# High and low parts of the feed-forward weight's seven operands: made in the projections and kept in DRAM, instead of at the change of stages

## The diff under test

The four sums and the split of all seven operands move into projection quads 3 to 6. A quad now has four rounds: in each, four 128x128 blocks of the weight are loaded (slots 0, 3, 6, 9), four sums of 128x128 are made on DVE, one ACT instruction makes the high part of all seven (128x896) and one DVE instruction the low part (slots 1, 4, 7, 10), and both parts are stored in DRAM (slots 2, 5, 8, 11). There are 16 rounds on one set of tiles; a round's load waits for the store of the one before. At the end of attention the two parts of each operand are loaded straight into their places (2 MB for an operand, before 1 MB), and no weight is split there. The freed slots of ACT, DVE and POOL get the first pair's statistics, transposes, the split of the adapter matrix and the first operand sum earlier. The diff, without the removed helpers and semaphores:

```diff
@@ Memory
-        self.w_op, self.w_full = [], []
+        self.w_op = []
         for o, at in zip(PRODUCTS, (92, 156, 108, 172, 124, 140, 60)):
             self.w_op.append([home(f"w_op{o}_{t}", [P, KC // 2, HALF], F32R, (at + 8 * i) * KB)
                               for i, t in enumerate(("hi", "lo"))])
-            self.w_full.append(home(f"w_full{o}", [P, KC // 2, HALF], F32, (at + 8) * KB))
-        self.w_block = {block: home(f"w_block{block[0]}{block[1]}", [P, HALF], F32, at * KB)
-                        for block, at in (((0, 1), 156), ((0, 0), 158), ((1, 1), 160), ((1, 0), 162))}
+        self.w_seven = home("w_seven", [P, len(PRODUCTS), P], F32, 156 * KB)
+        self.w_seven_hi, self.w_seven_lo = (home(f"w_seven_{t}", [P, len(PRODUCTS), P], F32R, at * KB)
+                                            for t, at in (("hi", 160), ("lo", 156)))
-        for o, at in zip(PRODUCTS, (0, 76, 4, 84, 196, 80, 192)):
+        for o, at in zip(PRODUCTS, (0, 196, 4, 84, 76, 80, 192)):
...
-        self.w_sums = {o: nc.dram_tensor(f"w_sum{o}", (P, KC // 2, HALF), F32).ap() for o in WF_SUMS}
+        self.w_dram = [nc.dram_tensor(f"w_op_{t}", (P, len(PRODUCTS), KC // 2, HALF), F32).ap() for t in ("hi", "lo")]
@@ schedule
+WF_BLOCKS = {A11: (0, 0), A12: (1, 0), S4: (1, 1), S1: (0, 1)}
+WF_SUMS = {S3: (S4, S1), S1: (S1, A11), S2: (S3, A11), A22: (A12, S2)}
+ROUNDS_LOADED, ROUNDS_MADE, ROUNDS_STORED = (0, 3, 6, 9), (1, 4, 7, 10), (2, 5, 8, 11)
+def wf_round(i, s, slots):
+    if i.const() and BLOCKS_FROM <= i.n < BLOCKS_FROM + 4 and s in slots:
+        return 4 * (i.n - BLOCKS_FROM) + slots.index(s)
+    return None
@@ sync_program
     def load_blocks(r):
-        for n, (k, h) in enumerate(((1, 1), (0, 1), (0, 0), (1, 0))):
-            for o in WF_SUMS:
-                if SUM_HOME[o] == (k, h):
-                    need(sp, g.wf_sum_stored[WF_SUMS.index(o)], r * DMA)
-            sp.dma_start(m.w_block[k, h][:, :],
-                         wf_v[:, 4 * k + r, h * HALF:(h + 1) * HALF]).then_inc(g.block_loaded[n], DMA)
-    def store_sums(r):
-        for n, o in enumerate(WF_SUMS):
-            sp.wait_ge(g.wf_sum, 4 * r + n + 1)
-            sp.dma_start(m.w_sums[o][:, r, :], m.w_block[SUM_HOME[o]][:, :]).then_inc(g.wf_sum_stored[n], DMA)
+        k, c = divmod(r, 4)
+        need(sp, g.wf_stored, 2 * r * DMA)
+        for o, (kb, nb) in WF_BLOCKS.items():
+            at = nb * HALF + c * P
+            sp.dma_start(m.w_seven[:, o, :], wf_v[:, 4 * kb + k, at:at + P]).then_inc(g.blocks_loaded, DMA)
+    def store_parts(r):
+        k, c = divmod(r, 4)
+        dst = [m.w_dram[t][:, :, k, c * P:(c + 1) * P] for t in range(2)]
+        sp.wait_ge(g.wf_lo, r + 1)
+        for t, part in enumerate((m.w_seven_hi, m.w_seven_lo)):
+            sp.dma_start(dst[t], part[:, :, :].bitcast(F32)).then_inc(g.wf_stored, DMA)
     def load_wf(o):
-        for h in range(2):
-            if o in WF_SUMS:
-                src = m.w_sums[o][:, 2 * h:2 * h + 2, :]
-            else:
-                k, n = WF_BLOCK[o][0] * KC // 2 + 2 * h, WF_BLOCK[o][1] * HALF
-                src = wf_v[:, k:k + 2, n:n + HALF]
-            sp.dma_start(wf_piece(m, o, h)[2], src).then_inc(g.wf_loaded[2 * o + h], DMA)
+        for t in range(2):
+            sp.dma_start(m.w_op[o][t][:, :, :].bitcast(F32), m.w_dram[t][:, o]).then_inc(g.wf_loaded[2 * o + t], DMA)
     def projection(i, s):
...
-        if i.const() and BLOCKS_FROM <= i.n < BLOCKS_FROM + 4:
-            if s == BLOCKS_LOADED:
-                load_blocks(i.n - BLOCKS_FROM)
-            if s == SUMS_STORED:
-                store_sums(i.n - BLOCKS_FROM)
+        if (r := wf_round(i, s, ROUNDS_STORED)) is not None:
+            store_parts(r)
+        if (r := wf_round(i, s, ROUNDS_LOADED)) is not None:
+            load_blocks(r)
     def load_x1(i, k):
...
         if i.at(0):
-            sp.wait_ge(g.scored, (BATCHES - 1 + k) * UNITS)
+            if k == 0:
+                sp.wait_ge(g.scored, (BATCHES - 1) * UNITS)
             sp.wait_ge(g.x1_stored[k], DMA)
     def attention(a):
...
         if a.at(BATCHES - 1):
+            load_x1(Step(0), 0)
+            load_x1(Step(0), 1)
             load_wf(A12)
-            load_x1(Step(0), 0)
             load_wf(S1)
-            load_x1(Step(0), 1)
+            sp.wait_ge(g.scored, BATCHES * UNITS)
             load_wf(S4)
@@ tensor_program
-            if a.at(BATCHES) and s in (5, 7):
-                turn_x2(Step(0), (s - 5) // 2)
+            if a.at(BATCHES) and s in (4, 6):
+                turn_x2(Step(0), s // 2 - 2)
     def product(i, o):
...
-            if i.at(0) and r % (2 * TERMS) == 0:
-                pe.wait_ge(*wf_low(g.wf_lo, o, k // 2))
+            if i.at(0) and r == 0:
+                for t in range(2):
+                    pe.wait_ge(g.wf_loaded[2 * o + t], DMA)
@@ scalar_program
+    def parts_high(r):
+        act.wait_ge(g.wf_sum, 4 * r + 4)
+        nc.scalar.activation(m.w_seven_hi[:, :, :], m.w_seven[:, :, :], ACT.Copy).then_inc(g.wf_hi, 1)
     def projection(i, s):
...
+        if (r := wf_round(i, s, ROUNDS_MADE)) is not None:
+            parts_high(r)
     def attention(a):
...
             if a.at(BATCHES):
-                if s in (1, 2):
-                    split_wf(A11, s - 1)
-                if s in (3, 4, 5):
-                    for h in range(2):
-                        split_wf((S1, A12, S4)[s - 3], h)
-                if s >= 6:
-                    turned_x2(Step(0), s - 6)
+                if s == 1:
+                    act.wait_ge(g.lb_loaded, 3 * DMA)
+                    nc.scalar.activation(m.lb_hi[:, :], m.lb_raw[:, :], ACT.Copy).then_inc(g.lb_hi, 1)
+                if s in (4, 6):
+                    turned_x2(Step(0), s // 2 - 2)
@@ vector_program
+    def wf_sums(r):
+        dve.wait_ge(g.blocks_loaded, 4 * (r + 1) * DMA)
+        for n, (o, (a, b)) in enumerate(WF_SUMS.items()):
+            if n >= 2:
+                dve.wait_ge(g.wf_sum, 4 * r + (1 if o == S2 else 3))
+            nc.vector.tensor_tensor(m.w_seven[:, o, :], m.w_seven[:, a, :], m.w_seven[:, b, :],
+                                    ALU.add if o == S2 else ALU.subtract).then_inc(g.wf_sum, 1)
+    def parts_low(r):
+        dve.wait_ge(g.wf_hi, r + 1)
+        dve.wait_ge(g.wf_sum, 4 * r + 4)
+        nc.vector.tensor_tensor(m.w_seven_lo[:, :, :], m.w_seven[:, :, :], m.w_seven_hi[:, :, :],
+                                ALU.subtract).then_inc(g.wf_lo, 1)
     def projection(i, s):
...
-        if i.const() and BLOCKS_FROM <= i.n < BLOCKS_FROM + 4 and s in SUMS_MADE:
-            wf_sum(i.n - BLOCKS_FROM, WF_SUMS[SUMS_MADE.index(s)])
+        if (r := wf_round(i, s, ROUNDS_MADE)) is not None:
+            wf_sums(r)
+            parts_low(r)
     def attention(a):
...
             if a.at(BATCHES):
-                if s in (1, 4):
-                    row_stats2(Step(0), s // 4)
-                    before_norm(Step(0), s // 4)
-                    norm(Step(0), s // 4)
-                if s in (2, 3):
-                    split_wf(A11, s - 2)
-                if s == 4:
-                    split_wf(S1, 0)
+                if s in (1, 2):
+                    row_stats2(Step(0), s - 1)
+                    before_norm(Step(0), s - 1)
+                    norm(Step(0), s - 1)
+                if s == 3:
+                    dve.wait_ge(g.lb_hi, 1)
+                    nc.vector.tensor_tensor(m.lb_lo[:, :], m.lb_raw[:, :], m.lb_hi[:, :], ALU.subtract).then_inc(g.lb_lo, 1)
                 if s == 5:
-                    split_wf(A12, 0)
-                if s == 7:
                     a_low(Step(0), A11)
                     a_low(Step(0), A12)
-                    attended(Step(BATCHES - 1), 1)
     def feed_forward(i):
         if i.at(0):
             a_low(i, A22)
-            for o in (S1, S2, S4):
-                sum_low(i, o)
-            split_wf(S4, 0)
-            dve.wait_ge(g.lb_hi, 1)
-            nc.vector.tensor_tensor(m.lb_lo[:, :], m.lb_raw[:, :], m.lb_hi[:, :], ALU.subtract).then_inc(g.lb_lo, 1)
+            sum_low(i, S1)
+            attended(Step(BATCHES - 1), 1)
+            sum_low(i, S2)
+            sum_low(i, S4)
@@ gpsimd_program
             if a.at(BATCHES):
-                if s in (3, 5):
-                    split_wf((S1, A12)[s // 2 - 1])
-                if s in (1, 4):
-                    inverse_std2(Step(0), s // 4)
-                if s == 6:
-                    split_wf(S4)
+                if s in (1, 2):
+                    inverse_std2(Step(0), s - 1)
+                if s == 7:
+                    operand_sum(Step(0), S1)
     def feed_forward(i):
         if i.at(0):
-            for o in SUMS:
+            pool.wait_ge(g.o_done, BATCHES * 2)
+            for o in (S2, S4, S3):
                 operand_sum(i, o)
```

(39 more changed lines are left out.)

## What the kernel has to compute

```python
def reference(x, ctx_4096, g_xattn, g_ffn, ...):          # x, ctx: (32, 128, 1024) fp32
    q, k, v = layernorm(x) @ Wq + bq, ctx @ Wk + bk, ctx @ Wv + bv   # 32 query heads, 8 key/value heads of 32
    x = x + tanh(g_xattn) * (softmax(q k^T / sqrt(32)) v @ Wo + bo)
    h = layernorm(x)
    lo = (h @ A[adapter]^T) @ B[adapter]^T                # rank 16, adapter chosen by batch, none for the first ones
    return x + tanh(g_ffn) * (h @ weight^T + bias + lo)   # weight (1024, 1024)
```

## Where the time went without the edit

| | |
|---|---|
| median of 3 runs | 1649.0 us (1648.87 to 1649.79) |
| span of the profiled execution | 1649.1 us |
| PE busy | 1604.1 us (97%) |
| DVE, ACT, POOL busy | 1034.0, 760.6, 761.1 us (63%, 46%, 46%) |
| share of the 16 DMA engines, whole span | 55.7%, 158 GB/s |
| granted TensorE clock, all 40 slices of the page | 9 (90% or more) |

### Its profile

How to read it: one execution, slowest core, us unless ns; L and a number is a source line. 1 busy time by engine, 2 the same in 40 slices (tenths; PEclk the granted TensorE clock), 3 DMA queues, 4 the chain that set the end, 5 groups by cost and what they waited for, 6 DMA issues and landing times.

```text
span 1649.1 us, 29337 instructions
## 1 busy us (share of the span) xinstructions
PE 1604.1 (97%) x9056; PEld 1297.7 (79%) x9056; DVE 1034.0 (63%) x1886; ACT 760.6 (46%) x2653; POOL 761.1 (46%) x601
## 2 busy tenths in 40 slices
PE   6999999999999999999999999999988999999998
PEld 5888888888888767777777777777766878778777
DVE  7454355466454466666666666666677676676664
ACT  4212222222123667777777777777762333323332
POOL 5303113023031455555555555555557657667575
PEclk9999999999999999999999999999999999999999
DMA  8767768878797675555555555555641222122121
GB/s 291 205 194 186 201 191 222 249 211 237 216 226 212 166 193 153 153 153 153 153 153 153 153 153 153 153 153 153 199 162 58 78 76 102 55 98 87 66 102 51
DMA packets 206549, 260.47 MB, mean 158 GB/s; under 512 B 18241, under 2 KB 159169, under 8 KB 206498
## 3 DMA queue, kind: packets, MB, share of 16 engines
q1 hardware_dynamic: 206498, 259.81, 55.7%
HBM read 175.85 MB, written 83.91 MB: 158 GB/s over the span
## 4 chain that ended last, share of the span: by engine, by line
PE 78%; POOL 7%; DVE 7%; issue 5%; ACT 1%; DMA 1%; POOLq 0%; DVEq 0%; SPq 0%; ACTq 0%
PE bank L706 31%; PE bank L765 21%; PE bank L730 7%; PE bank L844 7%; PE bank L719 6%; PE bank L746 4%; POOL x L1631 3%; POOL a_full L1617 3%; DVE a_op_lo L1403 2%; DVE stats L1370 1%; PE bank L801 1%; DVE parts L1412 1%; PE bank L860 1%; DMA cT_raw<-in_ctx 1%; POOL w_op_lo L1537 0%
## 5 line engine op out<-in xcount | busy, mean ns | idle before, releaser
L978 ACT ACTIVATE probs<-bank,neg_max 128x128 f32<-128x128 f32 x1024 | 361.9, 365 | 182.8 <-DVE neg_max L1284 182.8
L1564 POOL TENSOR_TENSOR probs<-probs,inv_sum 128x512 f32<-128x512 f32 x256 | 266.2, 1040 | 375.0 <-DVE inv_sum L1290 375.0
L1281 DVE TENSOR_REDUCE row_max<-bank 128x4 f32<-128x512 f32 x256 | 175.8, 687 | 107.3 <-PE bank L719 107.3
L978 ACT ACTIVATION_READ_ACCUMULATOR probs<-bank,neg_max 128x1 f32 x1024 | 207.8, 203 | 0.0
L1631 POOL TENSOR_TENSOR x<-x,parts 128x512 f32<-128x512 f32 x128 | 176.5, 1400 | 58.1 <-ACT parts L1061 51.9
L706 PE MATMUL bank<-xT_hi,wq_hi 128*128 128x512 f32 x512 | 200.5, 392 | 0.0
L706 PE MATMUL bank<-xT_lo,wq_hi 128*128 128x512 f32 x512 | 199.6, 390 | 0.0
L706 PE MATMUL bank<-xT_hi,wq_lo 128*128 128x512 f32 x512 | 199.3, 389 | 0.0
L730 PEld LDWEIGHTS bank<-ident,probs 128*128 128x128 f32 x1024 | 120.3, 140 | 82.9 <-issue 33.0
L844 PE MATMUL bank<-w_op_hi,a_op_hi 128*128 128x512 f32 x448 | 181.1, 404 | 3.5 <-POOL w_op_lo L1537 2.7
L844 PE MATMUL bank<-w_op_lo,a_op_hi 128*128 128x512 f32 x448 | 176.2, 393 | 0.0
(11 more groups left out here) (120 smaller groups left out, 3482.5 us busy)
## 6 DMA issues: line engine op xcount, KB each, us to landing
q_stack<-queries SPq DMA_DIRECT2D x96, 512.0 KB, 6.8
cT_raw<-in_ctx SPq DMA_DIRECT2D x32, 512.0 KB, 6.4
x_nat<-in_x SPq DMA_DIRECT2D x32, 512.0 KB, 6.6
queries<-ring_hi SPq DMA_DIRECT2D x64, 256.0 KB, 3.0
queries<-ring_lo SPq DMA_DIRECT2D x64, 256.0 KB, 3.8
x_in<-in_x SPq DMA_DIRECT2D x32, 512.0 KB, 8.8
attended<-x_out SPq DMA_DIRECT2D x32, 512.0 KB, 8.1
x<-attended SPq DMA_DIRECT2D x32, 512.0 KB, 3.8
```

The costliest lines, as they stand in the source:

```text
L978: ins = nc.scalar.activation(m.probs[s % 4][:, j, :], m.score_ps[s % 2][:, j * P:(j + 1) * P], ACT.Exp, bias=m.neg_max[:, s, j:j + 1], sca ...
L1281: nc.vector.tensor_reduce(m.row_max[:, s, :], m.score_ps[s % 2][:, :].rearrange("p (g k) -> p g k", g=GROUPS), AX_X, ALU.max).then_inc(g.r ...
L1564: nc.gpsimd.tensor_tensor(m.probs[s % 4][:, :, :], m.probs[s % 4][:, :, :], m.inv_sum[:, s, :].unsqueeze(2).broadcast_to([P, GROUPS, P]), ...
```

## Measured

The edit cost 2.1% of the run time.

The change made the kernel slower: 1683.0 us (1681.4 to 1685.8, 4 runs) against 1648.9 us, ratio 1.0209 (1.0194 to 1.0223), 34 us.

The account below looks back on a forecast made before the run. The prediction took PE to bound the kernel nearly everywhere and summed 1649 - 9 (change of stages) + 12 (opening stalls) + 5 (late transfers) = 1657 us, range 1637 to 1690 us.

Parts of the forecast that it names:

- the direction: Whole kernel: slower at chance 0.57, against 0.34 faster and 0.09 same.
- 9 us won at the change of stages: Change of stages: the weight's splits go, so PE waits less for the first pair's low parts; 9 us gained.
- 12 us lost by the rounds in the quads' openings: Quads 3 to 6, opening: DVE waits for late blocks ahead of the quad's x; PE stalls, 12 us lost.
- 5 us by all the others: Quads 3 to 6: fuller DMA queue and load, split, store on one set of tiles make transfers late; 5 us added.
- PE's waits fall from 14.8 to 5 us: Change of stages: PE's waits, 14.8 us in all, shrink to some 5 us.
- The new wait: Change of stages: next pair's rows queue behind three operands, 6 MB; PE waits some 5 us at that pair's transposes.
- 3 us of stall a quad: Quads 3 to 6, opening: DVE 3.5 to 5 us late with some 2 us spare, so PE stalls about 3 us each.
- 17 us for all of the projections: Projection quads 3 to 6: the loss terms of 12 us for opening stalls and 5 us for late transfers.
- their share rise to about 100%: DMA engines, quads 3 to 6: some 37,000 packets added, about 4,000 dropped; share rises from 74% to about 100%.

## Looking back

### Why the prediction had the direction right and the size wrong

The forecast was 8 us slower, 1657 us in 1637 to 1690; it was 34 us slower, 1683 us. The sum was 9 us won at the change of stages, 12 us lost by the rounds in the quads' openings and 5 us by all the others. (A quad is four batches of the projections. A round loads four blocks of the weight, makes their high and low parts and stores them; the changed kernel has four rounds in each of quads 3 to 6, the opening round first and the closing round last.)

**The gain at the change of stages had the right size, half of it by luck.** The forecast was 9 us; measured were 8.2 us, from the last matmul of the scores to the end; in five variants with the same operand loads this part took 438.6 to 441.2 us against 448.3 us before. But the forecast let PE's waits fall from 14.8 to 5 us, and they fell only to 11.2 us. PE's idle time in this part fell by 3.7 us, its busy time by 4.5 us (424.2 to 419.7 us), and the forecast had no term for that. By the granted clock (0.66 from 1220 to 1230 us and 0.83 from 1240 to 1260 us before; 0.61 and 0.88 from 1270 to 1290 us after) an estimated 3.2 of the 4.5 us are the clock. The new wait was forecast at the next pair's transposes, 5 us; it came at the adapter's product, 10.8 us, since DVE's program has the next pair's statistics ahead of the adapter's uT, and these waited 11.9 us for rows that were loaded behind 6 MB of operands.

**The cost of the opening round, 12 us for four quads, was right in kind and too small.** The forecast had DVE late by the round that stands ahead of the quad's x, and 3 us of stall a quad. With rounds in the opening but none at the close of the quads, six openings stalled 3.1 us each. But the whole price was 4.5 us a quad, 27.0 us over six against 18.5 us of stalls; the rest, mostly low clock behind the stalls, was not in the sum. For four quads that is 18 us.

**The step that failed is the 5 us for all the rounds behind the opening one: the closing round, and what the single queue does with it.** The forecast took these rounds to fit between the quad's other work. In the changed kernel SyncE's queue waits for the closing round's low part, then issues its two stores, four stores of finished queries and only then the next quad's x and its moments (mean and scale): 6.5 us later than before at quad 4, of which 1.6 are an earlier stall, and one issue after another from 290.8 to 303.4 us. The next round's blocks follow behind, DVE idles 12.3 us for them, and the longest stalls of PE come to 7.7 and 8.6 us. With three rounds a quad and none in the opening, the projections still took 16.3 us more than before, 3.3 us for each of five closings. With both kinds in quads 2 to 5, they took 30.9 us more, 7.7 us a quad. The forecast had 17 us for all of the projections, and they took 36.9 us.

**A second place was not seen: the end of the projections.** The last round ends in the last slot of quad 6, and the queue waits for its store before it may load attention's operands and the last quad's x. PE then waited 7.5 us for the keys of the first batch. With the rounds one quad earlier this wait was gone and the kernel took 1673.7 us, 9.3 us less. Four openings, three closings and this wait make an estimated 18.0 + 9.8 + 7.5 = 35.3 of the 36.9 us.

**The DMA engines were not full on average, but they were in bursts.** The forecast let their share rise to about 100%, over 246 us for four quads (the x of quads 4 and 5 was issued at 290.45 and 356.39 us, so four quads are 264 us). It was 80.4% from 180 to 530 us after, 81.0% before, with 25% more packets. That average hides a pattern: nothing moved from 290 to 292 us, while the queue waited for the low part; from 292 to 306 us the share was 0.97 to 1.05; from 308 to 312 us it was 0 again, while the queue waited for DVE. The Trainium skill (DMA: Bandwidth & Descriptors, Anatomy of one DMA — SWDGE (gpsimd) path) says that "any semaphore wait happens on the issuing sequencer before dispatch; the SDMA engines just consume their queues". The trace agrees: the queue's sequencer waited 33.6 us for its own stores and 10.9 us for low parts, and issued nothing in that time. Small pieces had a share too: with each round's parts stored contiguously the projections were 11.9 us shorter and the kernel took 1674.2 us. By which path is not shown; the same wait for stores was then 34.8 us.

**The main cause of the measured outcome:** rounds that stand at both ends of a quad, in the single in-order queue and in DVE's program ahead of the quad's x, make that x late. The same 16 rounds, three in each quad and none in the opening, with the last one early in quad 6, brought the kernel from 1683.0 to 1656.6 us, within 0.4% of the kernel before. 9.3 of these 26.4 us are what moving the rounds one quad earlier gave alone, and 16.3 us of the projections' loss stayed, in part made up by the gain at the change of stages. The place alone matters as much: making and storing three of a quad's four rounds one slot later, with the same bytes in the same pieces, cost another 26 us. Open stays how the 36.9 us divide between DVE's order, the queue's waits and the full engines in the bursts, since each of the edits moved more than one of them.

### What to carry to other kernels

Work moved into the idle time of an engine has to fit in the in-order queue that feeds it as well: list what stands behind its waits (a load that waits for a store is a wait of everything after it), and put it where the next critical load is not directly behind it. Average busy shares did not show this (DMA 80%, DVE 60%), since a wait of the queue leaves the engines idle and then full; the slack that counted was the 2 us between the last split of a quad's x and the first matmul that needs it (307.6 to 309.8 us in the kernel before). And a buffer used by turns of load, compute, store makes the queue wait once a turn; a second set of buffers might take that wait away, and so might a second engine's queue; neither was tried here.

### What the runs showed of the hardware

A PE stall of 7.7 us left the granted clock at 0.55 from 316 to 320 us and at 0.60 from 320 to 324 us, near the lower of its two levels (1.2 of 2.4 GHz), and at 1.00 from there; PE had resumed at 318.9 us. By these two stretches that costs an estimated 0.45 x 1.08 + 0.40 x 4.00 = 2.1 us beyond the stall itself. The wait of 1.8 us in quad 3 left the clock at 1.00 afterwards. The Trainium skill (TensorE: Matmul & The Clock Gate, Part 1: The HAM clock gate, What's actually happening) has a clock that falls to 1.2 GHz when the array was idle. The traces agree, with 0.50 granted from 392 to 400 us behind the longest wait of the projections, 8.6 us.

The added 512-byte pieces were cheaper for the engines than their number suggested: between 180 and 530 us 98,038 packets (mean 796 bytes) took 81.0% of them before, 46 ns each, and 122,191 packets (mean 647 bytes) 80.4% after, 37 ns each, at nearly the same bytes (78.00 and 79.08 MB).
